# Swapping two PSUM groups between ScalarE and VectorE in a three-layer CIN kernel

## The edit

Group 5 of each chunk is drained by ScalarE and group 6 by VectorE, where it was the other way round. Everything that counts letters of the string (semaphore values, buffer numbers) follows it; the slots of the woven-in work stay.

```diff
-GROUPS = "ADDADDADAD"
+GROUPS = "ADDADADDAD"
```

## What the kernel has to compute

```python
def _cin_layer(X0, Xi, W, b):          # X0: (512, 39, 16), Xi: (512, 39 or 128, 16)
    Wr = W.reshape(H, F0_, Fi)
    return jnp.einsum('hjk,bjd,bkd->bhd', Wr, X0, Xi) + b[None, :, None]
# Xi after layers 0, 1, 2, each summed over the 16 values: z (512, 384)
h = concatenate([z, dense_ctx], axis=1)
h = maximum(h @ W_top1 + b_top1, 0); h = maximum(h @ W_top2 + b_top2, 0)
y = h @ W_top3
```

## Baseline

| | before |
|---|---|
| median of 3 runs | 741.03 us |
| the profiled execution | 740.34 us |
| its span | 738.5 us |
| PE (matmul) busy | 673.5 us, 91% |
| VectorE busy | 574.2 us, 78% |
| GpSimd busy | 515.7 us, 70% |
| ScalarE busy | 501.7 us, 68% |
| chain that ended last | PE 46%, DVE 23%, POOL 11%, ACT 10%, issue 10% |

### Profiler output for the unedited kernel

The page is one execution under the profiler, slowest core; times in us unless marked ns, Lnnn a source line. Parts: engine busy times, 40 slices in busy tenths (PEclk is TensorE's granted clock), DMA queues, the critical chain, the costliest instruction groups (busy, mean ns, idle before and its releaser), DMA issues.

```text
span 738.5 us, 11257 instructions
## 1 busy us (share of the span) xinstructions
PE 673.5 (91%) x3093; PEld 500.1 (68%) x3093; DVE 574.2 (78%) x1727; ACT 501.7 (68%) x1476; POOL 515.7 (70%) x485
## 2 busy tenths in 40 slices
PE   3756999989998999999999999999999999999998
PEld 2334776666676787667666787667776787776865
DVE  2627889988898858988898858988889858989830
ACT  2626677777777748777767747777778748787632
POOL 6776888878887748877887848877865535656630
PEclk9867999999999999999999999999999999999999
DMA  8220000000000000000000000000000200000000
GB/s 244 82 70 3 4 4 2 3 3 4 4 3 2 3 2 4 4 3 3 2 4 3 3 3 4 3 3 3 2 2 1 73 22 1 0 1 2 0 1 0
DMA packets 8776, 10.72 MB, mean 15 GB/s; under 512 B 3792, under 2 KB 7504, under 8 KB 8457
## 3 DMA queue, kind: packets, MB, share of 16 engines
q1 hardware_dynamic: 3593, 8.68, 3.5%
q0 software_dynamic: 5120, 1.32, 2.0%
HBM read 9.99 MB, written 0.00 MB: 14 GB/s over the span
## 4 chain that ended last, share of the span: by engine, by line
PE 46%; DVE 23%; POOL 11%; ACT 10%; issue 10%; DMA 0%; POOLq 0%; DVEq 0%; SPq 0%; ACTq 0%
DVE sum_d L613 14%; PE bank L724 10%; PE bank L726 9%; PE bank L725 9%; POOL feat L346 7%; ACT products L451 5%; PE bank L747 5%; PE bank L739 3%; DVE z_low L581 3%; POOL sum_a L355 3%; PE bank L692 2%; DVE z_high L586 2%; ACT G L389 2%; PE bank L706 2%; PE bank L699 2%
## 5 line engine op out<-in xcount | busy, mean ns | idle before, releaser
L613 DVE SCALAR_TENSOR_TENSOR sum_d<-bank,x0T,sum_d 128x128 f32<-128x128 f32 x1280 | 345.2, 338 | 18.9 <-PE bank L726 18.8
L451 ACT ACTIVATE products<-bank,x0T 128x128 f32<-128x128 f32 x768 | 219.6, 372 | 145.5 <-PE bank L726 145.1
L724 PE MATMUL bank<-w_high,x_high 128*128 128x512 f32 (+1 forms) x640 | 277.5, 434 | 15.4 <-DVE sum_d L613 11.9
L726 PE MATMUL bank<-w_high,x_low 128*128 128x512 f32 (+1 forms) x640 | 249.2, 389 | 0.0
L725 PE MATMUL bank<-w_low,x_high 128*128 128x512 f32 (+1 forms) x640 | 248.8, 389 | 0.0
L346 POOL DMA_INDIRECT feat<-in_tables,idx x160 | 169.5, 1060 | 34.8 <-issue 20.7
L355 POOL TENSOR_TENSOR sum_a<-products 128x512 f32<-128x512 f32 x64 | 87.8, 1372 | 122.3 <-ACT products L451 122.3
L724 PEld LDWEIGHTS bank<-w_high,x_high 128*128 128x128 f32 x640 | 121.8, 190 | 51.5 <-DVE sum_d L613 15.0
L725 PEld LDWEIGHTS bank<-w_low,x_high 128*128 128x128 f32 x640 | 121.7, 190 | 24.5
L726 PEld LDWEIGHTS bank<-w_high,x_low 128*128 128x128 f32 x640 | 121.2, 189 | 24.7
L613 DVE SCALAR_TENSOR_TENSOR sum_d<-bank,x0T,first_products 128x128 f32<-128x128 f32 x256 | 71.9, 341 | 55.4 <-ACT first_products L451 26.7
(11 more groups left out here) (67 smaller groups left out, 556.1 us busy)
## 6 DMA issues: line engine op xcount, KB each, us to landing
feat<-in_tables,idx POOLq DMA_INDIRECT x160, 2.4
G<-in_w SPq DMA_DIRECT2D x1, 2496.0 KB, 9.5
w_sb<-in_w SPq DMA_DIRECT2D x1, 2496.0 KB, 9.8
feat<-in_wt SPq DMA_DIRECT2D x1, 768.0 KB, 4.8
feat<-in_wt SPq DMA_DIRECT2D x1, 512.0 KB, 5.9
G<-in_w0a SPq DMA_DIRECT2D x1, 448.0 KB, 3.6
G<-in_w0b SPq DMA_DIRECT2D x1, 448.0 KB, 4.7
G<-in_selections SPq DMA_DIRECT2D x1, 438.3 KB, 5.4
```

Of the source, the lines that this page charges most:

```text
L451: last = nc.scalar.activation(dst[:, at + i * HID:at + (i + 1) * HID], src[:, i * HID:(i + 1) * HID], ACT.Copy, scale=x0_column(t, c, j))
L613: nc.vector.scalar_tensor_tensor(sum_d[:, n % 2, at], src[:, at], x0_column(t, c, j), so_far, ALU.mult, ALU.add).then_inc(d_done, 1)
L724: mm(dst, x1_high[:, t % 2, at], w1_high[:, cols], start=True, stop=False)
L726: mm(dst, x1_low[:, t % 2, at], w1_high[:, cols], start=False, stop=True).then_inc(p_full, 1)
```

## Timing with the edit

Run time went down by 0.71%.

The changed kernel takes 736.73 us (median of 6 runs, 736.44 to 737.48); the kernel before took 742.07 us in its 6 runs (740.58 to 742.98). The ratio is 0.9929, 95% interval 0.9917 to 0.9941: 5.3 us less.

A forecast was written before the change was run, and what follows sets the result against it. It took PE as busiest (188.47 of 200 us), VectorE close behind, coupled by five PSUM banks. Drain waits of 2.4 us plus a few tenths of 15.0 us gave 3 us: 741.0 - 3.0 = 738.0 us, range 732.5 to 743.0.

The forecast's parts named there:

- Direction and range: Whole kernel: 738.0 us, range 732.5 to 743.0; faster by over 0.2% 0.54, within 0.2% 0.23, slower by over 0.2% 0.23.
- The sum of the 3 us: TensorE's waits for VectorE's drains: 2.4 us from five waits plus a few tenths of 15.0 us weight-load waits are recovered.
- ScalarE is early and VectorE late: PSUM drains: ScalarE waited for PE 144 times (145.1 us), VectorE 39 times (35.9 us); backlogged VectorE gets a later deadline.
- VectorE's two groups in a row after the split of x1: Fourth chunk of a tile: VectorE drained groups 34 and 35 in a row; the second becomes ScalarE's. No separate size given.
- GpSimd gains too: GpSimd's first addition needs ScalarE's third group, now one place earlier; it waited 139.0 us on such products.
- TensorE waited little for x2T: TensorE's product with x2T: x2T may arrive sooner, but PE waited little for it; no size given.
- The slow way: VectorE's groups 6 and 7 in a row delay z_low and next sums 0.25 us in each of 16 tiles: 745 us.

## Review

### Why the time fell, and where the prediction was right and wrong

The main cause of the 5.3 us is where GpSimd's additions fall. Two kinds of VectorE operation matter here, and both read two operands from SBUF: the spread, a multiplication that lays out gathered embeddings, and z_low, the subtraction that TensorE's layer 0 product of the next tile waits for. When an addition of GpSimd holds them up, they end 0.55 to 0.69 us after it has ended. ScalarE now finishes its third group of a chunk (ten groups) earlier, group 5 and not 6, and in the last chunk of a tile GpSimd's first addition moves from 1.26 to 0.60 us after TensorE has filled group 6. Its following additions then overlap less with the spread and the first z_low of the next tile. In every second tile the first z_low fell from 1554 to 1036 ns in the mean, in five of the other tiles the spread fell from 1.98 to 1.32 us. TensorE's step from group 6 to group 7, which waits for that z_low, fell from 1.57 to 1.14 us in the mean of 14 tiles, 6.0 us in sum over 15 of the 16 tiles.

Three kinds of intervention show it. With the swap in the last chunk alone the kernel took 737.1 us, with it in the first three alone 742.2 us, where the kernel before took 741.3 us beside them. In the profiled execution the first three chunks did gain 4.1 us in other places, where TensorE waits for x2T (the sum that it takes next) and for z_high (the last subtraction of a tile, also with two SBUF operands), and lost about as much at a late copy and in the last tile. With the whole swap but the first addition held back it took 748.4 us; the spread was then at 2.48 us and groups 5 to 7 took 6.2 us more, though part of that run's loss is that x2T came later (3.1 us). With the additions cut to 8 columns the two-operand operations were back at their bare length (z_low 686 ns) and the swap was 6.9 us slower than no swap.

The Trainium skill, page "SBUF — State Buffer", section "Who interferes with whom", says that a VectorE instruction with two SBUF inputs contends with a GpSimd instruction that reads SBUF, over a port pair held exclusively. The traces agree: z_low is stretched from 686 ns to up to 2431 ns in the kernel before, and the drains, with one large operand in PSUM, stay at 338 to 345 ns whether GpSimd adds in full or not. The same section says that issue order, not op shape, decides who blocks. The start times recorded here show that order only in part. In the kernel before, a spread that started 0.16 us ahead of an addition took 0.81 us and the addition 1.80 us, where one that nothing holds up takes 1.28; but a z_low that started 0.31 us ahead of an addition still ended 0.56 us after it.

The steps of the prediction:

- Direction and range (738.0 us, 732.5 to 743.0, faster with 0.54): the measured 736.7 us lies inside. The gain forecast was 3 us, the measured one 5.3 us. The sum of the 3 us counted waits whose relief proved worth nothing measurable, so that it came near is luck.
- That ScalarE is early and VectorE late, and so a later deadline for one of VectorE's groups (the latest moment at which its drain must be done) is the gain: the step that failed. The prediction calls it VectorE's third group; by the string it is the fourth of the chunk. The wait of TensorE's matmuls for VectorE's drains did not fall (11.9 us before, 13.1 us after), and that of its weight loads did (15.0 to 8.7 us). But with the swap in the first three chunks alone, where deadlines were relieved just the same, the kernel gained nothing in sum (742.2 us against 741.3 us). With GpSimd's additions cut to 8 columns and a tile's last diagonal copy on ScalarE made one group sooner, the order of the drains made no measurable difference (719.7 us swapped, 719.0 us not).
- That in the last chunk VectorE's two groups in a row after the split of x1 are relieved: true at its place, and small. In 14 tiles group 39 had started within 0.06 us of the end of group 34's drain, and in none of these after the change. From group 37 to the next tile 1.7 us came back over 15 tiles, and 1.4 us went again between groups 0 and 1. It could have been more, but ScalarE now drains group 35 ahead of its x0 copy, and the G product behind that copy comes 0.38 us later in each tile.
- That GpSimd gains too, as its first addition comes earlier, but that TensorE waited little for x2T: the earlier addition was read rightly and its worth was missed. The way to TensorE was mainly the length of VectorE's operations (its matmuls' wait for z_low fell from 7.3 to 3.1 us), and x2T gave the smaller part (2.6 to 0.3 us). The page before gave a hint: z_low at a mean of 973 ns for one shape is not one duration but a mix.
- The slow way, that groups 6 and 7 in a row delay z_low by 0.25 us a tile: it did not happen; TensorE's step that waits for z_low became shorter (1.57 to 1.14 us).
- Not foreseen: a tile's last diagonal copy, which ScalarE makes for TensorE's product with x2T (the G product), now stands behind a drain of ScalarE and holds that product ahead of group 18. This cost 0.45 us in each of six tiles of the changed kernel (1.3 us net over 15, as the first tile was 1.6 us shorter there) and 4.9 us with the additions cut. Nor were the 2.9 us of the last tile of the profiled execution.

The timed gain (5.3 us) is larger than that of the two profiled executions (3.3 us): the profiled execution of the kernel before, 740.3 us, lies 1.7 us under its median. The lower clock in the last tile does not stand in every execution of the changed kernel. Two of its six executions, the profiled one among them, have a mean granted clock of 0.979 and four have 0.981; their times do not differ (736.6 and 737.0 against 736.4 to 737.5 us). Whether the idle time ahead of it is in every execution stays open.

### What to carry to other kernels

Where one operation of one shape has a mean well above its shortest instance, look at what runs on the neighbouring engine at those moments before counting waits. For VectorE work with two SBUF operands that is GpSimd. Moving a piece of work by one place can move a third engine's operations off such a collision, and this may be worth more than the waits that the move was meant for. When the place of a drain is changed, list what now stands behind it on the same engine (here a diagonal copy and an x0 copy) and who waits for that.

### What the runs showed of the hardware

- What GpSimd's additions cost others was not expected: cutting them to 8 columns took 22.7 us off a 741.7 us kernel (3.1%) in whose chain of waits GpSimd had 11%, and TensorE did the same matmuls. This is not the price of the collisions alone, as the cut also makes x2T earlier; from group 6 to group 7, behind the first z_low, it took off 9.0 us over 15 tiles.
- A stretched VectorE operation ends at a fixed distance behind the GpSimd addition: 0.55 to 0.56 us for z_low (512 columns), 0.69 us for the spread (640 columns), whatever its start. Its length is thus set by GpSimd's end and not by how much of it overlapped.
- In seven z_low operations of the kernel before, the addition that held them up began only 0.1 to 0.6 us after them; in each of the seven a gather was running on GpSimd when z_low began. Five others, with an addition 0.2 to 0.3 us behind them and nothing running on GpSimd as they began, kept 0.68 us, and the addition took 1.5 to 1.6 us where it takes 1.28 by itself. Whether the gather is the reason was not tried.
- The gathers that GpSimd issues did not stretch VectorE: with the additions cut and all 160 gathers kept, 96 z_low operations had a mean of 686 ns; those of the kernel before that met no addition (21 of 96) had a median of 680 ns.
